# A Mamba stage on one core: the product with C for two states in one VectorE operation, and a ring of six states

## The chip, the core and the metric

The kernel runs on one NeuronCore of a Trainium2 chip. The metric is the time of the whole program on the device in microseconds (us). TensorE (PE) multiplies matrices, VectorE (DVE) and ScalarE (ACT) work elementwise, GpSimd (POOL) does so too, and SyncE (SP) issues transfers. Each engine takes its instructions strictly in its own order and waits at semaphores.

## What is computed

The program is a chain of four layers of an audio model, each with a token mixer and a feed-forward part. The change touches the first mixer only: three Mamba layers one behind another, beside them a bidirectional LSTM, and a product that joins both. Per layer, with 16 states for each of 256 channels:

```python
dt = softplus(einsum(dt_in, dw) + db);  A = -exp(Alog)
def step(h, inp):
    dt_t, B_t, C_t, u_t = inp
    dA = exp(dt_t[..., None] * A)
    h = dA * h + (dt_t * u_t)[..., None] * B_t[:, None, :]
    y = einsum('bcn,bn->bc', h, C_t)
    return h, y
y = ys + u * Dp
y = y * silu(z)
m = layernorm(m + y @ wo.T)
```

There are 64 sequences of 33 positions. The LSTM has 33 steps over all of them, each of which needs the one before.

## The kernel before

Channels lie on the 128 partitions, in two halves; positions lie along the free axis. The work of a layer is cut into five items of 13, 13, 13, 13 and 12 sequences (429 or 396 positions), so there are 15 items, numbered j, and item j has 16 states, numbered k. A running number g = 16 j + k counts the 240 states. What one state costs each engine:

- ScalarE, `decay(g)`: two exponentials write dA for both halves into one of two PSUM buffers. It waits until scan g-2 is done (`h_ready`).
- GpSimd: one product dBu = du x B[k] for both halves into one of two buffers. It too waits for scan g-2. At k = 10 it waits also for `du_done` of the next item and `m_scaled` of item j-2.
- VectorE, `scan(g)`: one scan over 858 (or 792) elements gives the state h in a ring `hst` of HR = 5 slots. Then `weigh(g)`, in place: h times C[k], the same C for both halves.
- TensorE, `add(g)`: two products with the identity add the two halves of the weighed state into the sum `py` in PSUM. It waits for `weighed`. A slot of the ring is free for scan g when add g-5 is done.
- SyncE loads B and C for two states at a time (four slots each), from rows that an earlier step wrote to memory. The slot of C is free when both states of the pair have been weighed.

All else of the stage is laid into this loop at fixed k, in a written order for each engine, and no engine can pass an instruction of its own list:

- TensorE, at g: first `add(g-1)`, then what belongs to k. k = 0, 1: the two delta projections of item j+1. k = 2 and 6: LSTM gates; k = 14: those of the next item's first step. k = 3, 5, 7, 8, 11: the projections of item j+2. k = 12 and 15: `back(j-1)`, three products for the centred output, and the average of its square for the norm. The second of these needs ScalarE's square, made in the next item at k = 0.
- ScalarE, at g: first `decay(g)`. k = 0 and 2: square and copy for the norm of item j-2, and the copy `var` of the average. k = 2, 6, 10: the LSTM gates (`lstm_gates`, last output `cz`); k = 3, 7, 11: tanh of the cell. k = 3, 4, 5: absolute value `e`, `pos`, exponential and series of softplus for item j+1. k = 7: logarithms, with a table load on either side; k = 11: the silus, with two table loads; k = 14: copy of the projected rows `xd`.
- VectorE, at g: `scan(g)`, `weigh(g-1)`. k = 1, 5, 9: three small operations of an LSTM cell (`lstm_c`); k = 2, 6, 10: one more (`lstm_h`). k = 1: `gate(j-1)`, the finished sum of the last item times silu(z). k = 8: `soften(j+1)`, four operations, and `back(j-2)`, one.

The LSTM steps lie in items 0 to 10, three in each. In item 0 the order differs a little, as the first items are prepared ahead of the loop.

Of the kernel before, what the change touches and what calls it, by code (L numbers as in the profile page):

```python
# [9 lines left out]
ALU = mybir.AluOpType  # L10
# [371 lines left out]
NL, DST, DCV, DIN, DTR, H2 = 3, 16, 4, 256, 32, 64  # L382
# [13 lines left out]
NI = NL * NSC  # L396
LAST = NI - NSC
BG, NBS = 2, 4
NGR = DST // BG
HR = 5  # L400
SER_A, SER_B, SER_C = 0.5673937377696069, -0.44049436669574327, 0.8059644831764592
PER_ITEM = 3
LSTM_ITEMS = S // PER_ITEM
# [2 lines left out]
def item(j):  # L406

    l, c = j // NSC, j % NSC
    return l, c * SCW, SEQS[c] * S
# [7 lines left out]
def mamba_lstm(nc, cst, w_dram, cw_dram, lstm_dram, xn, m, hT, norm):  # L417

    with ExitStack() as ctx:
        def sb(name, shape, dt=F32):  # L420
            return sbuf(nc, ctx, name, shape, dt)
# [26 lines left out]
        Cs = sb("Cs", [128, NBS, BG, SCW])  # L448
        dBu = sb("dBu", [128, 2, 2 * SCW])
        hst = sb("hst", [128, HR, 2 * SCW])  # L450
        wih = sb("wih", [128, 4, 2, H2])
# [94 lines left out]
        def _(pe):  # L546
            def mm(out, weight, moving, **kw):
                return nc.tensor.matmul(out, weight, moving, **kw)  # L548
# [122 lines left out]
            def add(g):  # L671
# [11 lines left out]
                for h in range(2):  # L683
                    last = mm(py[:, h, 0:n], cst["ident"], hst[:, g % HR, h * n:h * n + n], start=False, stop=(k == DST - 1))
                last.then_inc(y_added, 1)
# [246 lines left out]
        def _(dve):  # L932
            v = nc.vector
# [4 lines left out]
            def soften(j):  # L938
                l, at, n = item(j)
                dve.wait_ge(ser_ready, j + 1)  # L940
                t = ser[:, :, 0:n]
                v.scalar_tensor_tensor(out=t, in0=t, scalar=SER_C, in1=e[:, :, 0:n], op0=ALU.add, op1=ALU.mult).then_inc(ser_done, 1)
                dve.wait_ge(ln_ready, j + 1)
                dve.wait_ge(marked, j + 1)
                dve.wait_ge(ser_done, j + 1)
                v.copy_predicated(ln[:, :, 0:n], small[:, :, 0:n], t).then_inc(patched, 1)
                dve.wait_ge(patched, j + 1)
                dve.wait_ge(d_read, 2 * j + 2)
                v.tensor_tensor(dt[:, j % 2, :, 0:n], pos[:, :, 0:n], ln[:, :, 0:n], ALU.add).then_inc(dt_done, 1)
                dve.wait_ge(dt_done, j + 1)  # L950
                dve.wait_ge(u_gated, j + 1)
                if j >= 2:
                    dve.wait_ge(dBu_ready, DST * (j - 1))
                v.tensor_tensor(du[:, j % 2, :, 0:n], dt[:, j % 2, :, 0:n], u[:, j % 2, :, 0:n], ALU.mult).then_inc(du_done, 1)

            def gate(j):
                l, at, n = item(j)
                dve.wait_ge(y_added, DST * (j + 1))
                dve.wait_ge(z_gated, j + 1)
                if j >= 1:  # L960
                    dve.wait_ge(cent_ready, j)
                v.tensor_tensor(yz[:, :, 0:n], sz[:, j % 3, :, 0:n], py[:, :, 0:n], ALU.mult).then_inc(y_gated, 1)

            def back(j):
                l, at, n = item(j)
                dve.wait_ge(rstd_ready, j + 1)
                dve.wait_ge(cent_kept, j + 1)
                v.scalar_tensor_tensor(out=m[:, at:at + n], in0=cent[:, 0:n], scalar=W(l, "g"), in1=rstd[:, 0:n],
                                       op0=ALU.mult, op1=ALU.mult).then_inc(m_scaled, 1)

            def lstm_c(t):
                dve.wait_ge(gated, t + 1)
                if t >= 1:
                    dve.wait_ge(tc_ready, t)
                    dve.wait_ge(c_ready, t)
                v.scalar_tensor_tensor(out=ig[:, :], in0=act3[:, 0, :], scalar=1.0, in1=cz[:, 0, :],
                                       op0=ALU.add, op1=ALU.mult).then_inc(prods_ready, 1)
                v.scalar_tensor_tensor(out=act3[:, 1, :], in0=act3[:, 1, :], scalar=1.0, in1=cz[:, 1, :],
                                       op0=ALU.add, op1=ALU.mult).then_inc(prods_ready, 1)
                dve.wait_ge(prods_ready, 2 * t + 2)  # L980
                v.scalar_tensor_tensor(out=cz[:, 1, :], in0=act3[:, 1, :], scalar=0.5, in1=ig[:, :],
                                       op0=ALU.mult, op1=ALU.add).then_inc(c_ready, 1)

            def lstm_h(t):
                dve.wait_ge(tc_ready, t + 1)
                if t >= 2:
                    dve.wait_ge(hs_kept, t - 1)
                v.scalar_tensor_tensor(out=hr[:, t % 2, :], in0=act3[:, 2, :], scalar=1.0, in1=tc[:, :],
                                       op0=ALU.add, op1=ALU.mult).then_inc(r_ready, 1)

            def fuse(c):
                l, at, n = item(LAST + c)
                dve.wait_ge(fused, c + 1)
                v.scalar_tensor_tensor(out=hT[:, at:at + n], in0=gate_ps[:, 0:n], scalar=fb[:, :], in1=hT[:, at:at + n],
                                       op0=ALU.add, op1=ALU.add).then_inc(fused_added, 1)

            def scan(g):
                j = g // DST
                l, at, n = item(j)
                if g >= HR:  # L1000
                    dve.wait_ge(y_added, g - HR + 1)
                dve.wait_ge(dBu_ready, g + 1)
                dve.wait_ge(dA_ready, g + 1)
                v.tensor_tensor_scan(hst[:, g % HR, 0:2 * n], dA[:, g % 2, 0:2 * n], dBu[:, g % 2, 0:2 * n], 0.0, ALU.mult,  # L1004
                                     ALU.add).then_inc(h_ready, 1)

            def weigh(g):
                j, k = g // DST, g % DST
                l, at, n = item(j)
                q = g // BG  # L1010
                dve.wait_ge(h_ready, g + 1)
                dve.wait_ge(c_loaded[q % NBS], 16 * (q // NBS + 1))
                h = hst[:, g % HR, 0:2 * n].rearrange("p (a n) -> p a n", a=2)
                v.tensor_tensor(h, h, Cs[:, q % NBS, k % BG, 0:n].unsqueeze(1).broadcast_to([128, 2, n]),  # L1014
                                ALU.mult).then_inc(weighed, 1)

            soften(0)
            for g in range(NI * DST):
                j, k = g // DST, g % DST
                scan(g)  # L1020
                if g >= 1:
                    weigh(g - 1)
                if j < LSTM_ITEMS:
                    if k in (1 if j else 2, 5, 9):
                        lstm_c(PER_ITEM * j + (k - 1) // 4)
                    if k in (2 if j else 3, 6, 10):
                        lstm_h(PER_ITEM * j + (k - 2) // 4)
                if j >= 1 and k == 1:
                    gate(j - 1)
                if k == 8:  # L1030
                    if j + 1 < NI:
                        soften(j + 1)
                    if j >= 2:
                        back(j - 2)
                if k == 15 and j >= LAST + 2:
                    fuse(j - LAST - 2)
            weigh(NI * DST - 1)
            back(NI - 2)
            gate(NI - 1)
            fuse(NSC - 2)  # L1040
# [1984 lines left out]
```

## Time and profile before

| | us |
|---|---|
| median of three runs | 2282.3 |
| lowest and highest run | 2278.98, 2282.41 |
| profiled execution | 2273.52 |
| its span | 2271.7 |
| VectorE busy in the span | 1630.8 |
| TensorE busy | 1853.4 |
| first scan starts | 52.80 |
| last operation of VectorE in the stage starts | 859.07 |

The profile's page gives shares over the whole span. The stage that the change touches is a little over a third of it, from about 53 to 860 us. How it runs is read from the busy times of single stretches, from the waits, and from the lists in order of time. In these lists an operation's recorded length can reach past the start of the next one on its engine, as their ends overlap. A matrix product of 32-bit numbers appears as two records.

### The profile page before, as it was taken

The numbers are of one execution on the slowest core, as the hardware profiler recorded it, in microseconds if no ns is written. First come the engines' busy times: TensorE is split into PE (matmuls) and PEld (weight loads), VectorE is DVE, ScalarE is ACT, GpSimd is POOL, SyncE is SP. The second block draws the span as 40 slices with busy tenths as digits, with TensorE's granted clock in tenths as the row PEclk, the third lists the DMA queues.
The fourth block names the chain that finished last, engine by engine and source line by source line (L and its number), as shares of the span: only waits on it lengthen the run. The fifth ranks groups of instructions, "written<-read, shape, count | busy, mean of one in ns | idle before, by whom it ended". The sixth has DMA issues, their size and how long they took to land. (4 is left out here: it accounts for less than half of the span.)

```text
span 2271.7 us, 49503 instructions
## 1 busy us (share of the span) xinstructions
PE 1853.4 (82%) x19504; PEld 1398.8 (62%) x19504; DVE 1630.8 (72%) x2517; ACT 1312.8 (58%) x2645; POOL 1045.7 (46%) x812
## 2 busy tenths in 40 slices
PE   7888898888888776567838777889678699999998
PEld 5444444444433335455627677767677599999997
DVE  2999999999999984438583332145444489988997
ACT  5777777776776543023514333333365388888886
POOL 1777777776777760530006666600170033333333
PEclk9999999999999997567858998889799699999999
DMA  3544454444444421510127777610560231211000
GB/s 124 156 129 138 122 147 126 140 128 129 125 133 138 136 76 41 101 26 1 36 78 202 211 213 222 188 51 1 190 182 26 83 128 62 73 59 57 38 4 22
DMA packets 91866, 240.87 MB, mean 106 GB/s; under 512 B 16426, under 2 KB 39668, under 8 KB 89204
## 3 DMA queue, kind: packets, MB, share of 16 engines
q1 hardware_dynamic: 76612, 212.07, 30.7%
q0 software_dynamic: 9408, 18.93, 3.7%
q10 hardware_dynamic: 5616, 6.72, 0.9%
q8 instruction: 155, 2.54, 0.5%
q14 instruction: 75, 0.61, 0.1%
HBM read 222.36 MB, written 15.30 MB: 105 GB/s over the span
## 5 line engine op out<-in xcount | busy, mean ns | idle before, releaser
L1079 POOL TENSOR_TENSOR dBu<-du,Bs 128x858 f32<-128x858 f32 (+1 forms) x240 | 588.8, 2455 | 207.5 <-DVE hst L1004 93.8
L548 PE MATMUL py<-hst,ident 128*128 128x429 f32 (+1 forms) x960 | 416.2, 564 | 98.0 <-DVE hst L1014 97.5
L1004 DVE TENSOR_TENSOR_SCAN hst<-dA,dBu 128x858 f32<-128x858 f32 (+1 forms) x240 | 458.1, 1909 | 17.5 <-ACT dA L853 14.1
L853 ACT ACTIVATE dA<-dt,negA 128x416 f32<-128x416 f32 (+1 forms) x480 | 269.5, 597 | 178.7 <-DVE hst L1004 175.9
L548 PEld LDWEIGHTS py<-hst,ident 128*128 128x128 f32 x960 | 183.5, 202 | 295.7 <-DVE hst L1014 170.6
L2082 POOL DMA_INDIRECT xi<-token_rows,take x152 | 150.2, 988 | 371.7 <-issue 364.0
L2582 POOL TENSOR_TENSOR hm<-h,mw 128x264 f32<-128x264 f32 x128 | 90.6, 708 | 393.3 <-DVE h L2563 393.3
L2239 ACT ACTIVATE eh<-ph,wb 128x128 f32<-128x128 f32 x480 | 136.3, 371 | 202.9 <-PE ph L2119 138.4
L1014 DVE TENSOR_TENSOR hst<-hst,Cs 128x858 f32<-128x858 f32 (+1 forms) x240 | 246.9, 1029 | 0.0
L2460 PE MATMUL pg<-hs,wh 128*128 128x68 f16 x6144 | 218.5, 194 | 5.9 <-issue 5.9
L2460 PE MATMUL pg<-xm,wi 128*128 128x68 f16 x6144 | 214.5, 195 | 8.1 <-issue 5.2
L2460 PEld LDWEIGHTS pg<-xm,wi 128*128 128x128 f16 x6144 | 201.8, 98 | 14.2 <-ACT pg L2506 8.3
L2460 PEld LDWEIGHTS pg<-hs,wh 128*128 128x128 f16 x6144 | 204.1, 97 | 10.1 <-issue 6.4
L2185 DVE COPY yo<-po 128x128 f32<-128x128 f32 x152 | 43.7, 288 | 226.6 <-PE po L2129 116.8
L2119 PE MATMUL ph<-xT,wb 128*128 128x128 f32 x960 | 149.4, 305 | 64.5 <-DVE xT L2179 55.5
L2119 PEld LDWEIGHTS ph<-xT,wb 128*128 128x128 f32 x960 | 132.9, 214 | 75.7 <-DVE xT L2179 65.7
L2087 POOL DMA_INDIRECT expert_rows<-yo,give x120 | 121.5, 1013 | 89.5 <-DVE yo L2185 65.9
L2506 ACT ACTIVATE pg<-bz 128x1224 f32<-128x1224 f32 x128 | 153.0, 1196 | 6.3 <-PE pg L2455 2.3
L2129 PE MATMUL po<-wb,eh 128*128 128x128 f32 x960 | 137.6, 291 | 0.9 <-DVE yo L2185 0.9
L2129 PEld LDWEIGHTS po<-wb,eh 128*128 128x128 f32 x960 | 128.6, 208 | 1.1 <-DVE yo L2185 1.0
L2553 DVE TENSOR_TENSOR prod<-z 128x544 f32<-128x544 f32 x128 | 114.7, 896 | 16.3 <-ACT z L2516 16.3
L2515 ACT ACTIVATE z<-pg,scale 128x544 f32<-128x544 f32 x128 | 90.0, 703 | 22.7 <-PE pg L2460 22.7
(449 smaller groups left out, 3188.2 us busy)
## 6 DMA issues: line engine op xcount, KB each, us to landing
wb<-sf_w SPq DMA_DIRECT2D x96, 514.0 KB
Bs<-bc_rows SPq DMA_DIRECT2D x96, 429.0 KB, 4.7
Cs<-bc_rows SPq DMA_DIRECT2D x96, 429.0 KB, 3.6
mw<-route_weights SPq DMA_DIRECT2D x8, 2112.0 KB
wb<-gf_w SPq DMA_DIRECT2D x24, 514.0 KB
Bs<-bc_rows SPq DMA_DIRECT2D x24, 396.0 KB, 5.0
Cs<-bc_rows SPq DMA_DIRECT2D x24, 396.0 KB, 4.0
mb<-route_masks SPq DMA_DIRECT2D x8, 1088.0 KB, 5.6
```

Source lines behind the costliest of these rows:

```text
L548: return nc.tensor.matmul(out, weight, moving, **kw)
L853: last = a(o, by_seq(dt[:, j % 2, h, 0:n])[:, :, 1:S], ACT.Exp, scale=negA[:, l, h * DST + k:h * DST + k + 1])
L1004: v.tensor_tensor_scan(hst[:, g % HR, 0:2 * n], dA[:, g % 2, 0:2 * n], dBu[:, g % 2, 0:2 * n], 0.0, ALU.mult, ALU.add).then_inc(h_ready, 1)
L1014: v.tensor_tensor(h, h, Cs[:, q % NBS, k % BG, 0:n].unsqueeze(1).broadcast_to([128, 2, n]), ALU.mult).then_inc(weighed, 1)
L1079: g_.tensor_tensor(dBu[:, g % 2, 0:2 * n].rearrange("p (a n) -> p a n", a=2), du[:, j % 2, :, 0:n], Bs[:, q % NBS, k % BG, 0:n].unsqueeze( ...
L2082: pool.indirect_dma_start(xi[:, j % UN, :], None, xs, bass.IndirectOffsetOnAxis(ap=take[:, j:j + 1], axis=0)).then_inc(taken[j % UN][0], 16)
L2087: pool.indirect_dma_start(ys, bass.IndirectOffsetOnAxis(ap=give[:, d:d + 1], axis=0), yo[:, d % UN, :], None).then_inc(given[d % UN][0], 16)
L2119: last = nc.tensor.matmul(ph[:, j % 2, f * ST:(f + 1) * ST], wb[:, j % UN, f * 128:(f + 1) * 128], xT[:, j % UN, :], start=True, stop=True)
L2129: last = nc.tensor.matmul(po[:, j % 2, 0:D], eh[:, j % 3, f, :], wb[:, j % UN, F + f * D:F + (f + 1) * D], start=(f == 0), stop=(f == FC - 1))
L2239: last = nc.scalar.activation(eh[:, j % 3, f, :], ph[:, j % 2, f * ST:(f + 1) * ST], act_fn, bias=wb[:, j % UN, W1 + W2 + f:W1 + W2 + f + 1])
L2460: return nc.tensor.matmul(pg[q][:, bank, c:c + CB], (wh if u else wi)[:, wp, q * HE + e, GO[z_] * D:(GO[z_] + 1) * D], rhs, start=False, s ...
L2506: a(pg[q][:, :, 0:PERB * CB], bz[:, q, :, :], ACT.Copy).then_inc(seeded[q], 1)
```

## The change

`HR` becomes 6. `weigh` is called for even g only, with the number of the pair's first state, and multiplies two neighbouring slots of the ring in one operation of 2 x 2 x 429 elements, each state with its own C. It is issued behind the scan of g for the states g-2 and g-1. It waits until both scans are done, and counts both states as weighed at its end. The last pair follows behind the loop.

```diff
-HR = 5
+HR = 6
...
-                dve.wait_ge(h_ready, g + 1)
+                dve.wait_ge(h_ready, g + BG)
                 dve.wait_ge(c_loaded[q % NBS], 16 * (q // NBS + 1))
-                h = hst[:, g % HR, 0:2 * n].rearrange("p (a n) -> p a n", a=2)
-                v.tensor_tensor(h, h, Cs[:, q % NBS, k % BG, 0:n].unsqueeze(1).broadcast_to([128, 2, n]),
-                                ALU.mult).then_inc(weighed, 1)
+                h = hst[:, g % HR:g % HR + BG, 0:2 * n].rearrange("p k (a n) -> p k a n", a=2)
+                v.tensor_tensor(h, h, Cs[:, q % NBS, :, 0:n].unsqueeze(2).broadcast_to([128, BG, 2, n]),
+                                ALU.mult).then_inc(weighed, BG)
...
                 scan(g)
-                if g >= 1:
-                    weigh(g - 1)
+                if g >= BG and g % BG == 0:
+                    weigh(g - BG)
...
-            weigh(NI * DST - 1)
+            weigh(NI * DST - BG)
```

TensorE's `add`, with `pe.wait_ge(weighed, g + 1)`, the decay factors, dBu and all other orders stay as they are.

## Rows read from the trace of the kernel before

**Rows 1.** The page, part 1: busy time, share, instructions of each engine.
```profile
PE 1853.4 (82%) x19504; PEld 1398.8 (62%) x19504; DVE 1630.8 (72%) x2517; ACT 1312.8 (58%) x2645; POOL 1045.7 (46%) x812
```

**Rows 2.** Busy time in a stretch: stretch, length, engines, PE clock, DMA share, GB/s.
```profile
400.00:500.00 100.00, 86.21 (x328) 45.17 (x324) 98.63 (x92) 72.34 (x147) 74.55 (x31) 0.95 0.44 131
```

**Rows 3.** Waits, 60 to 800 us: who for whom, us in total, times, longest.
```profile
DVE hst L1004 <- ACT dA L853: 11.6, 21, 2.2
```

**Rows 4.** VectorE in order of time, item 7: start, length, operation [idle before].
```profile
427.98 1.94 DVE L1004 TENSOR_TENSOR_SCAN hst<-dA,dBu 128x858 f32<-128x858 f32 x1
...
433.58 0.22 DVE L976 SCALAR_TENSOR_TENSOR ig<-gate_ps,cz 128x64 f32<-128x64 f32 x1
433.71 0.22 DVE L978 SCALAR_TENSOR_TENSOR gate_ps<-gate_ps,cz 128x64 f32<-128x64 f32 x1
...
435.06 1.94 DVE L1004 TENSOR_TENSOR_SCAN hst<-dA,dBu 128x858 f32<-128x858 f32 x1
...
442.64 1.03 DVE L1014 TENSOR_TENSOR hst<-hst,Cs 128x858 f32<-128x858 f32 x1
443.59 1.94 DVE L1004 TENSOR_TENSOR_SCAN hst<-dA,dBu 128x858 f32<-128x858 f32 x1
...
446.39 0.22 DVE L976 SCALAR_TENSOR_TENSOR ig<-gate_ps,cz 128x64 f32<-128x64 f32 x1
...
453.13 1.94 DVE L1004 TENSOR_TENSOR_SCAN hst<-dA,dBu 128x858 f32<-128x858 f32 x1 [0.41 <-ACT dA L853]
...
460.90 1.94 DVE L1004 TENSOR_TENSOR_SCAN hst<-dA,dBu 128x858 f32<-128x858 f32 x1
...
470.42 1.95 DVE L1004 TENSOR_TENSOR_SCAN hst<-dA,dBu 128x858 f32<-128x858 f32 x1
...
481.62 1.94 DVE L1004 TENSOR_TENSOR_SCAN hst<-dA,dBu 128x858 f32<-128x858 f32 x1
```

**Rows 5.** TensorE in order of time, end of item 7.
```profile
471.97 1.54 PE L548 MATMUL side<-u,w 128*64 128x396 f32 x4
...
477.16 1.60 PE L548 MATMUL py<-hst,ident 128*128 128x429 f32 x4
...
480.60 1.14 PE L548 MATMUL gate_ps<-xn,wih 128*64 128x64 f32 x16
...
482.61 1.66 PE L548 MATMUL py<-hst,ident 128*128 128x429 f32 x4
484.11 0.88 PE L548 MATMUL side<-sq,avg 128*128 128x429 f32 x2
```

**Rows 6.** ScalarE in order of time, item 7.
```profile
431.38 0.53 ACT L810 ACTIVATE var<-side 128x429 f32<-128x429 f32 x1 [0.29 <-PE side L548]
...
432.75 1.14 ACT L853 ACTIVATE dA<-dt,negA 128x416 f32<-128x416 f32 x2
...
439.11 0.53 ACT L776 ACTIVATE e<-side 128x429 f32<-128x429 f32 x1 [0.48 <-PE side L548]
...
445.63 1.14 ACT L853 ACTIVATE dA<-dt,negA 128x416 f32<-128x416 f32 x2
...
464.59 0.26 ACT L835 ACTIVATE tc<-cz 128x64 f32<-128x64 f32 x1 [0.57 <-DVE cz L981]
...
469.15 1.14 ACT L853 ACTIVATE dA<-dt,negA 128x416 f32<-128x416 f32 x2
```

**Rows 7.** GpSimd in order of time, items 6 and 7.
```profile
407.61 1.71 POOL L1079 TENSOR_TENSOR dBu<-du,Bs 128x858 f32<-128x858 f32 x1 [6.16 <-DVE m L968]
...
440.01 2.59 POOL L1079 TENSOR_TENSOR dBu<-du,Bs 128x858 f32<-128x858 f32 x1 [0.50 <-DVE hst L1004]
```

**Rows 8.** ScalarE, then VectorE, in order of time, item 0.
```profile
66.06 0.53 ACT L776 ACTIVATE e<-side 128x429 f32<-128x429 f32 x1 [1.42 <-PE side L548]
...
69.11 1.95 DVE L1004 TENSOR_TENSOR_SCAN hst<-dA,dBu 128x858 f32<-128x858 f32 x1 [2.23 <-ACT dA L853]
```

**Rows 9.** VectorE in order of time, end of item 14.
```profile
845.63 0.98 DVE L962 TENSOR_TENSOR yz<-sz,py 128x792 f32<-128x792 f32 x1 [1.46 <-PE py L548]
```

## The prediction, made before the change was run

> **What bounds the kernel now.** The shares of busy time come first, and they mislead: over the whole span TensorE is busiest [rows 1]. The table by stretches is the view that counts. In the Mamba stage, from about 53 to 860 us, VectorE is busy 98.6 us of 100, TensorE 86, ScalarE 72 and GpSimd 75 [rows 2]. So there the stage is as long as VectorE's own list of work, and what is outside the stage is not touched by the change. The waits of VectorE in that stage are small: its scans waited for ScalarE's decay factors 11.6 us in all, 21 times [rows 3]. The lists in order of time of one item (item 7; the others look alike) show how near the other engines run behind. I call s0, s1, ... the start of the scans of states 0, 1, ... of an item, and lc the three small operations of an LSTM cell.
>
> **The part that is meant: one product for two states.** A product of one state is recorded at 1.03 us, but what it takes on VectorE is the distance from its start to the next start: 442.64 to 443.59, 0.95 us; scan and product together take 443.59 to 446.39, so a scan takes 1.85 us [rows 4]. Operations of 64 elements follow each other 0.13 us apart (433.58 to 433.71). Between 64 and 858 elements the step therefore grows by about 1.03 ns for each element, so the product of 1716 elements takes 0.95 + 858 x 1.03 ns = 1.83 us against 2 x 0.95 = 1.90. Saved: 0.07 us x 120 pairs = 8.4 us. The bounds are 0 (the trace has no product with four-level operands) and the most that a small step can be, 120 x 0.13 = 15.6 us; I take 8.4, from the slope. The Trainium skill, page "VectorE: DVE Perf Modes", section on the TRN2 errata, prices a 32-bit product of two tensors at (N + 151) cycles of 0.96 GHz, which is 1.05 us for 858 and by it an estimate of 0.157 us x 120 = 19 us saved; the record of 1.03 us agrees with it, the step does not, as the records overlap.
>
> **The ring of six** costs no time. It is needed as a pair must stay until the second add is done. Scan g now waits for the add of g-6 instead of g-5; the walk below never makes it late. The loads of C are released by the same pair as before (SP waits for both states of it already), so SP's queue, which holds the loads of B behind them, moves by under 1 us of the six states that it is ahead.
>
> **The part that moves: when a state reaches TensorE.** Before, state g-1 is multiplied right behind scan g. Now both g-2 and g-1 are multiplied behind scan g, g even, and TensorE learns of both at the end of the double product. An even state comes a scan and a product later. TensorE adds states in order, and its other work (average for the norm, delta projections, LSTM gates) is queued behind given adds. ScalarE waits for that work, in its own order, with the decay factors and LSTM gates behind it. So I walk one item with the steps of [rows 4 to 7], each engine taking its next instruction when it and its operands are free, and compare with item 7 as recorded (s0 427.98, s2 435.06, lc of state 5 446.39, s8 453.13, s9 460.90, s12 470.42, next s0 481.62: 53.64 us).
>
> (1) s0 to s2, before 7.08 us. After s0 (1.85) comes the double product of the last item's states 14 and 15; it ends 3.8 us after s0, where state 14 had been done at 0.1. TensorE comes to add 14 at 4.4: from the end of product (10,11) it has a projection, an add and the norm's products to do (471.97 to 477.16, 5.2 us), three more adds of 1.5 (482.61 to 484.11) and the LSTM gates of 2.0 (480.60 to 482.61), 11.7 us in the 11.1 that VectorE takes to the end of product (14,15). Add 14 lasts to 5.9 and the average behind it, recorded 0.88 us, to 6.8 (before: 484.11 - 481.62 + 0.88 = 3.4) [rows 5]. ScalarE's copy of it and the LSTM's gates behind it take 431.38 to 432.75 = 1.37 us [rows 6], so the gates are there at 8.2. VectorE would start lc at 1.85 + 1.83 + 1.85 = 5.53 and so waits 2.6 us. With lc and the gate (433.58 to 435.06, 1.48 us; the gate needs add 15, done at 7.7, hidden), s2 is at 9.7: +2.6.
> (2) s2 to lc of state 5, before 11.33. The double product of 0 and 1 ends 3.8 after s2; add 0 goes to 5.3, and only then comes the second delta projection, recorded 0.88: ScalarE's read of it starts at 6.25 and not at 439.11 - 435.06 = 4.05. Two decays, the exponential, the series and the LSTM gates follow in its order, 439.11 to 445.63 = 6.5 us: lc at 12.85, where VectorE would be ready at 11.2. +1.5. That such a late projection ends at VectorE is seen in item 0 of before: ScalarE's read waited 1.42 for TensorE at 66.06, and scan 5 then 2.23 us for its decay at 69.11 [rows 8].
> (3) lc to s8, before 6.74. ScalarE's decay 7, copy, two table loads, logarithms and decay 8 take from 445.63 to 453.13, 7.5 us, less about 0.3 that it waited for lc, and lc starts 0.1 to 0.2 behind their start: 7.1, and VectorE is ready at 6.2. +0.35.
> (4) s8 to s9, before 7.77: the softplus steps are as before, but two states are multiplied in front: 1.85 + 1.83 + 4.96 = 8.65, +0.9.
> (5) s9 to s12, before 9.52: one state's product less; ScalarE's silu block starts with its cell 0.65 earlier, at 464.59 - 0.65, and its end (decay 12, 469.15 + 1.14) sets s12: -0.65.
> (6) s12 to the next s0, before 11.20: four scans and two double products, 11.06: -0.15.
>
> The sum is +4.55 us an item. Ten items with LSTM steps (1 to 10): +46. Item 0 has no item before it, and its late projection is late already: +1. Items 11 to 14 have no LSTM. Their gate itself waits: add 14 from 3.8, average, add 15, end 7.7 against 5.5: +2.1. Scan 6 waits for decay 6 1.0; scan 8 waits 2.0 against 0.41 in the row of item 7, as the first projection (2.7 us, behind add 2) now also makes ScalarE late; (4) to (6) as above without the cell: +5 for each of 11 and 12. Item 13 projects nothing: +3. Item 14 has the late gate and its tail: the last gate waits behind two adds and not one (it waited 1.46 already [rows 9]): +3.5. Sum: 46 + 1 + 10 + 3 + 3.5 = 63.5.
>
> **GpSimd** makes dBu from the moment the scan two back is done. Recorded alone, beside a scan, it takes 1.71 us; begun beside a product 2.59 [rows 7], which is the rest of the product and 1.71. The Trainium skill, page "SBUF — State Buffer", section "Who interferes with whom", says that a VectorE operation with two SBUF inputs and a GpSimd one that reads SBUF exclude each other. By that rule, the trace agrees: a product that began 0.16 earlier and lasts 1.03 leaves 0.87, and 0.87 + 1.71 = 2.58. Behind an even scan the double product holds it until 1.92, so dBu is done at about 1.92 + 1.71 = 3.63, and the second scan from there wants it at 3.68: nothing or 0.2 us. Scan 10, which now follows scan 9 without a product, needs a dBu begun 0.2 after scan 9 started: hidden by lc with LSTM (0.53), 0.2 late without. I take 2.5 us in all, between 0 and 120 x 0.25 = 30. That makes +66.
>
> **Against its own time**: the profiled execution took 2273.5 us, span 2271.7; it would take 2339.5. The median of the runs is 8.8 above it, and I carry the difference over: 2282.3 + 66 = 2348.3, so 2348.
>
> **Rivals.**
> (a) Only the saving: TensorE and ScalarE take up the delay in their slack, and the time falls by 8.4 to 2273.9. For it: most decays waited for a scan, so ScalarE has air. Against it: in (1) the average is 3.4 us later and VectorE's lc had come 0.8 us behind its operands (432.75 to 433.58). It decides only if add 14 could be done within 1.8 us of s0, and its product starts after 1.85. 6 in 100.
> (b) One wait an item: the one in (1) stands, but the one in (2) and the longer one at s8 are covered, as the later s2 lets ScalarE run ahead. Then each item has +2.6 - 0.5: 15 x 2.1 = +31, 2313. Against it: (2) starts from s2 and TensorE's part of it can't start earlier. 20 in 100.
> (c) GpSimd as the second bound: each pair waits 0.25 us for dBu, or a double product begins just when dBu still holds the memory. +28 beside the rest: 2376. 12 in 100.
> (d) The walk's forecast, 2335 to 2362: 62 in 100.
>
> The range takes (b) in and most of what (c) adds: 2308 to 2370. A measurement of this kernel tells about 0.2% (4.6 us) from no change. Faster by more: 0.06; within: 0.03; slower: 0.91.
>
> **What would show it.** In the profile after: 120 products of 128x1716 with steps of 1.83; the stage some 64 us longer, its VectorE share down from 98.6 to about 91; a wait of 2 to 2.7 us for ScalarE's gates (cz) in front of the cell behind scan 1, and of 1.6 behind scan 5; in items 11 to 14 the gate (yz) waiting 2.1 for TensorE; scans 8 and 12 waiting about 1 us for dA; ScalarE's read of the second delta projection waiting near 2 us in every item (0.48 before it in the item walked). I am wrong if the waits behind scan 1 are under 1 us, or if the scans wait for dBu in most pairs.

## The result and the profile after

The median of eight runs is 2372.3 us against 2279.2 us before (also eight): 93 us more, ratio 1.0403, interval 1.0389 to 1.0418. Forecast were 2348 us and a range up to 2370, starting from a median of three runs of before, 2282.3. The sign and the place were right, the size was too small: 66 us foretold, 93 measured.

The profiled execution took 2380.7 us, span 2378.9, 107 us more than the one of before. From the first scan to the last operation of VectorE in the stage it is 53.10 to 956.36 = 903.3 us, before 52.80 to 859.07 = 806.3: 97.0 us. The other 10 us lie in stages that the change does not touch. In the profiles of all kernels here the rest behind the stage took 1412 to 1429 us, with no relation to the edits. So I explain the 97.

The page of after, its parts 1 and 5, answering to [rows 1], and the group of the single products on the page of before (busy us, mean ns of one | idle us before them):

```profile
PE 1871.9 (79%) x19504; PEld 1406.7 (59%) x19504; DVE 1627.3 (68%) x2397; ACT 1309.3 (55%) x2645; POOL 1051.2 (44%) x812
...
L1014 DVE TENSOR_TENSOR hst<-hst,Cs 128x1716 f32<-128x1716 f32 (+1 forms) x120 | 229.1, 1909 | 0.0
```

```profile
L1014 DVE TENSOR_TENSOR hst<-hst,Cs 128x858 f32<-128x858 f32 (+1 forms) x240 | 246.9, 1029 | 0.0
```

The table by stretches, answering to [rows 2] (stretch, length, PE, PEld, DVE, ACT and POOL busy, clock, DMA share, GB/s):

```profile
400.00:500.00 100.00, 84.68 (x329) 45.56 (x327) 87.22 (x71) 66.02 (x134) 67.33 (x30) 0.95 0.42 127
```

VectorE's waits in the stage, of after (who for whom, us in total, times, longest), answering to [rows 3]:

```profile
DVE hst L1004 <- ACT dA L853: 47.3, 39, 7.8
DVE ig L976 <- ACT cz L831: 44.6, 21, 3.1
DVE hT L994 <- PE gate_ps L548: 19.3, 5, 6.7
DVE yz L962 <- PE py L548: 15.7, 5, 5.3
```

These four came to 27.3 us before (14.1 for dA, 2.0 for cz, 9.7 for gate_ps, 1.5 for py) and come to 126.9 now. The growth of 99.6 us, less the 8 that the operation saves, is the longer stage to within 6 us. Item 7 of after in order of time, first VectorE, then ScalarE, then TensorE, to be read against [rows 4 to 6]:

```profile
461.90 1.98 DVE L1014 TENSOR_TENSOR hst<-hst,Cs 128x1716 f32<-128x1716 f32 x1
463.81 1.93 DVE L1004 TENSOR_TENSOR_SCAN hst<-dA,dBu 128x858 f32<-128x858 f32 x1
468.47 0.22 DVE L976 SCALAR_TENSOR_TENSOR ig<-gate_ps,cz 128x64 f32<-128x64 f32 x1 [2.73 <-ACT cz L831]
...
469.96 1.94 DVE L1004 TENSOR_TENSOR_SCAN hst<-dA,dBu 128x858 f32<-128x858 f32 x1
471.82 1.92 DVE L1014 TENSOR_TENSOR hst<-hst,Cs 128x1716 f32<-128x1716 f32 x1
473.65 0.22 DVE L988 SCALAR_TENSOR_TENSOR hr<-gate_ps,tc 128x64 f32<-128x64 f32 x1
...
483.95 0.22 DVE L976 SCALAR_TENSOR_TENSOR ig<-gate_ps,cz 128x64 f32<-128x64 f32 x1 [1.66 <-ACT cz L831]
...
491.57 1.95 DVE L1004 TENSOR_TENSOR_SCAN hst<-dA,dBu 128x858 f32<-128x858 f32 x1 [1.33 <-ACT dA L853]
```

```profile
467.09 0.53 ACT L810 ACTIVATE var<-side 128x429 f32<-128x429 f32 x1 [3.94 <-PE side L548]
...
477.30 0.53 ACT L776 ACTIVATE e<-side 128x429 f32<-128x429 f32 x1 [2.87 <-PE side L548]
```

```profile
464.67 1.66 PE L548 MATMUL py<-hst,ident 128*128 128x429 f32 x4
466.17 0.88 PE L548 MATMUL side<-sq,avg 128*128 128x429 f32 x2
```

The double product takes 471.82 to 473.65, 1.83 us, on VectorE. State 14's add stands at 464.67, 4.6 us behind s0 (460.07), and the average for the norm behind it. ScalarE waited 3.94 us for that average with the LSTM gates behind it, and VectorE 2.73 us for the gates. The same happens at the second delta projection (2.87 on ScalarE, then 1.66 on VectorE). These are the steps of the walk.

At the ends of the last items there is something that the walk did not have. VectorE, then TensorE, of after around the starts of items 13 and 14, and TensorE's granted clock in three stretches (last figures of a line: clock, DMA share, GB/s):

```profile
815.48 0.67 DVE L994 SCALAR_TENSOR_TENSOR hT<-gate_ps,fb,hT 128x429 f32<-128x429 f32 x1 [3.24 <-PE gate_ps L548]
...
825.42 1.05 DVE L962 TENSOR_TENSOR yz<-sz,py 128x858 f32<-128x858 f32 x1 [3.74 <-PE py L548]
...
885.41 1.05 DVE L962 TENSOR_TENSOR yz<-sz,py 128x858 f32<-128x858 f32 x1 [5.30 <-PE py L548]
...
928.02 1.81 DVE L1004 TENSOR_TENSOR_SCAN hst<-dA,dBu 128x792 f32<-128x792 f32 x1 [7.76 <-ACT dA L853]
...
937.48 0.66 DVE L994 SCALAR_TENSOR_TENSOR hT<-gate_ps,fb,hT 128x429 f32<-128x429 f32 x1 [4.24 <-PE gate_ps L548]
```

```profile
811.68 1.60 PE L548 MATMUL py<-hst,ident 128*128 128x429 f32 x4
813.12 0.88 PE L548 MATMUL gate_ps<-m,fw 128*128 128x429 f32 x2
813.84 1.60 PE L548 MATMUL gate_ps<-hs,fw 128*128 128x429 f32 x2
...
819.89 3.23 PE L548 MATMUL py<-hst,ident 128*128 128x429 f32 x4 [3.00 <-DVE hst L1014]
```

```profile
816.90:819.90 3.00, 0.01 (x1) 0.01 (x1) 3.00 (x3) 1.14 (x2) 1.76 (x1) 0.98 0.00 0
819.90:822.90 3.00, 3.00 (x4) 1.50 (x5) 1.79 (x1) 0.00 (x0) 2.92 (x2) 0.50 0.66 192
823.80:825.30 1.50, 1.50 (x6) 0.81 (x5) 0.00 (x0) 1.32 (x3) 0.00 (x0) 1.00 0.19 66
```

From item 12 on, `fuse`, the product that joins Mamba and LSTM, stands on TensorE at state 13 behind add 12, and VectorE's operation with its result ahead of the next s0. It comes late now (815.48, waited 3.24). And add 14 found TensorE idle for 3.0 us. Its clock fell from 0.98 to 0.50, that is to its level of 1.2 GHz, and the add took 3.0 us instead of 1.5. The gate behind it waited 3.74 and, an item later, 5.30 us; 2.1 were foretold.

An idle stretch of this length does not always do it. TensorE was idle for 3.06 us up to 842.02 as well, and then had 1.00 (first line below). It fell again in item 14, behind 3.74 us idle, where add 10 took 2.87 us instead of 1.5 (second line). The norm's average of item 13 stands behind that add, and with it, in ScalarE's order, the dA of scan 14.

```profile
842.00:845.00 3.00, 2.98 (x8) 1.43 (x8) 2.40 (x2) 2.99 (x5) 2.65 (x2) 1.00 0.66 178
...
918.60:921.20 2.60, 2.60 (x4) 1.37 (x5) 1.65 (x1) 0.00 (x0) 2.25 (x2) 0.53 0.00 0
```

### The profile page after: what moved, and what is told of

Read it like the earlier page. It is cut to its first block and busy times, and to the rows that moved or that the text cites. A ratio compares the mean times of both kernels' runs of the same rounds, so it can differ in the third digit from the quotient of the medians.

```text
span 2378.9 us, 49263 instructions
## 1 busy us (share of the span) xinstructions
PE 1871.9 (79%) x19504; PEld 1406.7 (59%) x19504; DVE 1627.3 (68%) x2397; ACT 1309.3 (55%) x2645; POOL 1051.2 (44%) x812
## 5 line engine op out<-in xcount | busy, mean ns | idle before, releaser
L1079 POOL TENSOR_TENSOR dBu<-du,Bs 128x858 f32<-128x858 f32 (+1 forms) x240 | 596.4, 2487 | 288.3 <-DVE hst L1004 150.4
L548 PE MATMUL py<-hst,ident 128*128 128x429 f32 (+1 forms) x960 | 432.7, 584 | 182.8 <-DVE hst L1014 182.8
L548 PEld LDWEIGHTS py<-hst,ident 128*128 128x128 f32 x960 | 192.1, 211 | 387.5 <-DVE hst L1014 237.8
L1014 DVE TENSOR_TENSOR hst<-hst,Cs 128x1716 f32<-128x1716 f32 (+1 forms) x120 | 229.1, 1909 | 0.0
```

Of the source, the lines that this page charges most:

```text
L1014: v.tensor_tensor(h, h, Cs[:, q % NBS, :, 0:n].unsqueeze(2).broadcast_to([128, BG, 2, n]), ALU.mult).then_inc(weighed, BG)
L1079: g_.tensor_tensor(dBu[:, g % 2, 0:2 * n].rearrange("p (a n) -> p a n", a=2), du[:, j % 2, :, 0:n], Bs[:, q % NBS, k % BG, 0:n].unsqueeze( ...
```

## Experiments

All ratios are against the kernel before, run on the same chip in turns with it. Two theories stood at first. The one of the prediction: TensorE gets the even states late, and what stands behind them is passed on to ScalarE and back to VectorE. The rival: the double operation itself, or what it does to GpSimd.

**The ring alone.** `HR = 6` in the kernel before.

> The kernel before with a ring of six states and nothing else. Theory (late states): the ring has no part in the loss, ratio to before 1.000, within 0.002, and item 7 again 53.6 us. Rival (the ring's larger stride or place in memory slows VectorE or GpSimd): part of the 93 us shows here, ratio 1.005 or more.

2279.2 us, ratio 0.9991 (0.9976 to 1.0006). The ring costs nothing.

**Late states alone.** The kernel before with the ring of six, and one wait of TensorE changed:

```diff
             def add(g):
...
-                pe.wait_ge(weighed, g + 1)
+                pe.wait_ge(weighed, g + 2 - g % 2)
```

> The kernel before with a ring of six; VectorE's order and its single products are untouched, but TensorE's add of an even state waits until the odd state behind it is weighed too. So even states reach TensorE a scan and a product later, and VectorE, ScalarE and GpSimd have their old lists and their old rhythm. Theory of the late states: each item's waits for the LSTM gates behind scans 1 and 5 come back, each about 0.9 us shorter than in the changed kernel, as a single product ends the pair: 1.5 to 3 us an item and 10 or more at the last items, 2310 to 2335 us, ratio 1.013 to 1.024. Rival (the uneven rhythm of VectorE's list, and GpSimd's share of the memory, are what costs): ratio under 1.003.

2339.3 us, ratio 1.0217 (1.0186 to 1.0248), above the expected size. VectorE has its old list, with single products, and the waits come back all the same. Its waits, in the order as above:

```profile
DVE hst L1004 <- ACT dA L853: 26.6, 28, 6.4
DVE ig L976 <- ACT cz L831: 24.2, 20, 2.1
DVE hT L994 <- PE gate_ps L548: 16.5, 5, 6.7
DVE yz L962 <- PE py L548: 10.7, 5, 3.1
```

One wait of TensorE is worth 50 us here, over half of the loss, though the pair is ready 0.88 us sooner behind its scan than in the change.

**The change without late states.** What of the rest is the operation or the rhythm of VectorE's list? In the next two, the adds read the normed input and wait only for scan g+1, so the weighed states are left out of the sum. The second is the twin, from the kernel before with a ring of six. In both, a scan also waits until its slot's old state has been weighed, as the adds no longer tell it.

```diff
             def add(g):
...
-                pe.wait_ge(weighed, g + 1)
+                pe.wait_ge(h_ready, min(g + 2, NI * DST))
...
-                    last = mm(py[:, h, 0:n], cst["ident"], hst[:, g % HR, h * n:h * n + n], start=False, stop=(k == DST - 1))
+                    last = mm(py[:, h, 0:n], cst["ident"], xn[:, 0:n], start=False, stop=(k == DST - 1))
```

> The changed kernel in which TensorE's adds read the normed input instead of the weighed state and wait only until scan g+1 is done (this leaves the weighed states out of the sum; the double products are still made). VectorE's list is that of the change, TensorE is never late. Theory that late states are the whole loss: as fast as its twin from the kernel before or 7 us faster. Theory that a second part is the uneven rhythm of VectorE's list against ScalarE's two long blocks (scan 8 wanted 1.0 us sooner behind scan 5, scan 12 as much behind scan 9): waits for dA of about 1 us at each of scans 8 and 12, so some 20 to 30 us slower than its twin, less the 7 saved: 2285 to 2305 us.

> The twin: the kernel before (ring of six) with the same adds, which read the normed input and wait until scan g+1 is done (the weighed states are left out of the sum; the single products are still made). Both theories: 2270 to 2282 us, ratio 0.996 to 1.001, as TensorE was hardly waited for before; item 7 at 53.6 us.

The changed list takes 2298.0 us (ratio 1.0066, 1.0042 to 1.0091), its twin 2288.9 (1.0035, 1.0016 to 1.0053), somewhat above what was expected of it. Between them are 9 us by the medians and 12.0 by the stages of their profiles (825.6 and 813.6), where the change itself costs 93 and 97. So some 84 us of the loss hang on when TensorE gets the states; the list alone is still slower by about 10 and not faster by 8. The slowest run of the twin, 2293.5, is faster than the fastest with the changed list, 2295.9. The waits of VectorE with the changed list:

```profile
DVE hst L1005 <- ACT dA L853: 27.8, 32, 2.0
DVE ig L976 <- ACT cz L831: 8.9, 8, 1.7
DVE hst L1005 <- POOL dBu L1080: 6.7, 20, 2.1
```

and of the twin:

```profile
DVE hst L1005 <- ACT dA L853: 18.5, 27, 4.2
...
DVE ig L976 <- ACT cz L831: 5.1, 7, 0.9
```

The rhythm is a real second part, but a small one. ScalarE's two long blocks meet a list that wants scans 8 and 12 sooner behind scans 5 and 9. And GpSimd is late for 20 scans, where the twin waited for dBu only at the start (2.1 us): 4.6 us more.

**One projection at a time.** In the change, TensorE makes the norm's average ahead of add 14; or the second delta projection ahead of add 0.

```diff
+                if k == 15 and j >= 1 and j < NI - 1:
+                    back(j - 1, 15)
                 if g >= 1:
                     add(g - 1)
```

> The changed kernel, but TensorE makes the norm's average (state 15's place) ahead of add 14 instead of behind it. Theory: the wait of 2.6 us for ScalarE's gates behind scan 1 goes in items 2 to 10; in its place the gate waits for add 15, 0.8 to 1.4 us, so 1.2 to 1.8 us an item are gained, and some 0.7 in each of items 11 to 14: 2350 to 2360 us, ratio 1.031 to 1.036. The wait behind scan 5 stays at 1.6. Rival (GpSimd or the operation): no change from 2372.

```diff
+                if k == 1 and j + 1 < NI:
+                    delta(j + 1, 1)
                 if g >= 1:
                     add(g - 1)
```

> The changed kernel, but TensorE makes the second delta projection (state 1's place) ahead of add 0. Theory: ScalarE's wait for it (2.87 us in item 7) falls under 0.5, and with it the waits of VectorE at scan 5 (0.9), behind scan 5 (1.7) and partly at scan 8: 2 to 2.5 us an item in items 1 to 13, 2340 to 2350 us, ratio 1.027 to 1.031. The wait of 2.7 behind scan 1 stays. Rival (GpSimd or the operation): no change from 2372.

The average: 2364.5, ratio 1.0372 (1.0355 to 1.0390), a gain of some 7 us where 12 to 22 were expected. The wait for the gates behind scan 1 fell from about 2.6 to between 0.8 and 1.7 us in items 2 to 10, but then the gate waited for add 15, 14 times and 17.3 us in all (15.7 in 5 before the edit). The projection: 2375.0, ratio 1.0425 (1.0401 to 1.0449): nothing, where 22 to 32 were expected. The wait behind scan 5 went as foretold, and scan 8 took its place: from s6 to s8 item 8 took 8.27 us, in the change 6.85. The logarithms ahead of decay 8 stand behind a copy of the first projection of item j+2, and that projection stands on TensorE behind add 2. So the late adds hold at least three things in each item, the average, the second delta projection and this one. With one of them freed, VectorE waits for the next.

**TensorE's order turned as a whole.** Side work first, then the adds of a pair; and with the gate one scan later.

```diff
-                if g >= 1:
-                    add(g - 1)
                 if k in (0, 1) and j + 1 < NI:
...
+                if g >= BG and g % BG == 0:
+                    add(g - 2)
+                    add(g - 1)
```

> The changed kernel; TensorE does what belongs to g first and then, for even g, the adds of g-2 and g-1. VectorE, ScalarE and GpSimd as in the changed kernel. Theory (the loss is TensorE's other work standing behind adds that wait for the double product, and ScalarE behind that work): nearly all of the 93 us goes. What stays is the gate at state 1, which waits for adds 14 and 15 (3.8 + 3.0 us behind s0 against 6.1 with LSTM, 5.5 without): 0.8 to 1.4 us an item; so 2280 to 2295 us, ratio 1.000 to 1.007, item 7 at 53.5 to 55. Rival (the pair of waits for GpSimd's dBu, or the double operation, costs on VectorE): the loss stays above 40 us.

> As the run with the adds behind, and VectorE's gate of the last item moved behind scan 2, ahead of the double product. Theory: the last wait for TensorE goes, and the saving of the operation is left, 7 us: 2268 to 2278 us, ratio 0.995 to 0.999. Rival: as above.

> The kernel before, with TensorE's other work at g ahead of add g-1 and nothing else: what the reordering alone is worth without the change. Theory: the kernel before has hardly a wait for TensorE's work, so ratio 0.998 to 1.001; its gate at state 1 may come a little later.

The first takes 2369.9 us (1.0391, 1.0353 to 1.0429), the second 2342.6 (1.0270, 1.0245 to 1.0296), the kernel before with the same turn 2280.4 (1.0005, 0.9986 to 1.0024). The expectation of the first two fell: I had thought of TensorE's other work as waiting only for the adds. TensorE's waits and ScalarE's of the first of them:

```profile
PEld gate_ps L548 <- DVE hr L990: 48.4, 10, 4.9
...
ACT u L749 <- PE side L548: 30.9, 11, 4.1
```

The LSTM step at state 2 needs `hr`, which VectorE makes behind the double product. TensorE now stands there with free adds behind it, and the projection of item j+2 comes later still. In the kernel before, with a product after every scan, either order does.

**ScalarE's blocks.** Decay 8 ahead of the logarithms, decay 12 ahead of the silus; on the last kernel, and on the kernel before.

```diff
+                if k == 7:
+                    decay(g + 1)
                 if k == 7 and (j + 1 < NI or j >= 2):
                     logs(j + 1 if j + 1 < NI else None, j - 2 if j >= 2 else None)
```

> The run with the adds behind and the gate later, and on ScalarE the decay factors of state 8 ahead of the logarithms (two table loads) and those of state 12 ahead of the silus (two table loads). If the 60 us left in that run come from the rhythm (two scans running, so scan 8 starts 5.5 us after scan 5 ends and not 6.5, and scan 12 so after scan 9, while ScalarE's blocks take as long as ever), the waits of scan 8 (3.3 us in item 7) and scan 12 (0.7) go: 4 us in each of some 13 items, 2285 to 2300 us, ratio 1.003 to 1.009. If they come from a projection that is late on TensorE, they move to the softplus steps behind scan 8 and the gain is under 25 us.

> The kernel before with the decay factors of states 8 and 12 made ahead of ScalarE's two blocks with table loads, nothing else. Its waits for dA are 14 us in all, most of them at scans 8 and 12: 2266 to 2275 us, ratio 0.994 to 0.998. If VectorE only waits elsewhere instead, 1.000.

On the change with the turned order: 2317.6 us, ratio 1.0131 (1.0100 to 1.0161), over 1% less than without. The waits for dA fell from 54.8 to 8.4 us, and 18.8 for cz and 10.2 for py are left. That is less than I expected of it, but it is the nearest that the double product came. On the kernel before: ratio 1.0013 (0.9996 to 1.0031), nothing gained. Scans 8 and 12 no longer wait (s6 to s8 5.72 us in item 7, before 6.21), but s12 to s14 takes 6.85 and not 5.60: the block delays the factors behind it. No version beat the kernel before.

**GpSimd and the memory.** Ring of six, and two single products in the place of the double one; and the double product right behind its own second scan.

```diff
-                if g >= 1:
-                    weigh(g - 1)
+                if g >= BG and g % BG == 0:
+                    weigh(g - 2)
+                    weigh(g - 1)
```

> Ring of six, and behind each even scan two single products of 858 elements in place of one of 1716: the order of the change without its operation. Theory (TensorE gets the states late): most of the loss stays. The even state is there 0.9 us earlier than in the changed kernel, so two waits an item (for the LSTM gates behind scans 1 and 5) are each about 0.9 us shorter, and the products cost 7 us more: 2340 to 2365 us, ratio 1.027 to 1.038. Rival (the double operation itself is slow, or holds GpSimd off the memory): back to within 10 us of before, ratio under 1.005.

```diff
-                if g >= BG and g % BG == 0:
-                    weigh(g - BG)
+                if g % BG == BG - 1:
+                    weigh(g - BG + 1)
```

> The changed kernel, but each double product stands right behind its own second scan (scans 0, 1, product of 0 and 1, scans 2, 3, ...), a scan earlier than in the change, TensorE's order unchanged. Theory of the late states: TensorE has the pair 1.9 us earlier, the waits for its work go, and a double product that must wait for its own scan costs 0.1 to 0.3 us: 2285 to 2310 us, ratio 1.003 to 1.014. Second mechanism, seen in the run with two single products (a second product stood 1.7 us longer while GpSimd made dBu): here dBu and the double product wait for the same scan; where GpSimd is first, VectorE waits for all of its 1.7 us, which would add up to 120 x 1.7 = 200 us: 2400 us or more, with double products of 3.6 us in the list.

The two single products take 2442.6 us (1.0710, 1.0692 to 1.0727), far worse than any theory said. VectorE and GpSimd of it:

```profile
484.26 3.55 DVE L1014 TENSOR_TENSOR hst<-hst,Cs 128x858 f32<-128x858 f32 x2
487.74 3.77 DVE L1004 TENSOR_TENSOR_SCAN hst<-dA,dBu 128x858 f32<-128x858 f32 x2
```

```profile
482.58 4.32 POOL L1081 TENSOR_TENSOR dBu<-du,Bs 128x858 f32<-128x858 f32 x2 [2.97 <-DVE hst L1004]
```

Two products take 484.26 to 487.74, 3.5 us, and 1.98 where no dBu is waiting (465.60 to 467.58). The longest single one is recorded at 2.87 us, and the mean over all 240 is 1.74, before 1.03. The 0.71 us between, 240 times, are 170 us, and the stage is 166.5 us longer than before (972.8). The even scan has released a dBu; it waits behind the first product, comes in between the two and runs its 1.7 us, and the second product stands meanwhile. One operation leaves no such gap: fused, the pair takes 1.83 to 1.90. Here is the true merit of the fusion, in an order that the kernel before doesn't have.

The double product behind its own scan takes 2390.2 us (1.0470, 1.0440 to 1.0499), near the second mechanism's 2400 and far from the 2285 to 2310 of the late states alone. VectorE of it:

```profile
477.37 3.65 DVE L1014 TENSOR_TENSOR hst<-hst,Cs 128x1716 f32<-128x1716 f32 x1
...
484.80 2.02 DVE L1014 TENSOR_TENSOR hst<-hst,Cs 128x1716 f32<-128x1716 f32 x1
```

and the group of the double products on its page, with two of VectorE's waits:

```profile
L1014 DVE TENSOR_TENSOR hst<-hst,Cs 128x1716 f32<-128x1716 f32 (+1 forms) x120 | 331.8, 2765 | 11.2 <-DVE hst L1004 0.4
...
DVE hst L1004 <- ACT dA L853: 12.0, 18, 2.2
DVE ig L976 <- ACT cz L831: 0.5, 2, 0.3
```

Both wait for the same scan. Where GpSimd has the memory first, the product takes 3.65 us, where not, 2.02. Its records sum to 331.8 us against 229.1 in the change, which is 103 us. The stage is only 18 us longer than in the change (921.0 us). The four waits came to 25.7 us (12.0 for dA, 0.5 for cz, 9.7 for gate_ps, 3.5 for py) and not 126.9, so 101 us of waiting are gone; the earlier release and the slower list of VectorE both have a part in that. On the other side each product starts 2.02 us behind the start of its own scan, and not the 1.85 of a product that was ready: 20 us in 120. 103 + 20 - 101 are 22 us, for the 18 of the stage.

**TensorE's clock.** The change, with four products of weight zero ahead of add 14 of items 12 and 13. VectorE fills their tile of zeros ahead of the loop.

```diff
+                if k == 15 and j in (12, 13):
+                    for _ in range(4):
+                        mm(py[:, 0, 0:item(j)[2]], zero[:, :], xn[:, 0:item(j)[2]], start=False, stop=False)
                 if g >= 1:
                     add(g - 1)
```

> The changed kernel with four products with zero weights (they add nothing to the sum) on TensorE ahead of add 14 in items 12 and 13, where it had stood idle for 3 us. Theory: TensorE's clock fell to half because of that idle stretch (granted 0.50 while add 14 took 3.0 us instead of 1.5); filled, add 14 takes 1.5 us at clock 1.0, and the gate at state 1 of item 13 waits about 2.2 us instead of 3.7, that of item 14 about 3.5 instead of 5.3. The whole falls by 3 us, too little to be told by time alone. If the clock isn't the cause, both waits stay.

2376.1 us, ratio 1.0380 (1.0337 to 1.0423), not to be told from the change. TensorE and the two gates:

```profile
813.07 3.04 PE L549 MATMUL py<-xn,zero 128*128 128x429 f32 x8
816.24 1.71 PE L549 MATMUL py<-hst,ident 128*128 128x429 f32 x4
```

```profile
820.15 1.05 DVE L967 TENSOR_TENSOR yz<-sz,py 128x858 f32<-128x858 f32 x1 [2.11 <-PE py L549]
...
878.76 1.05 DVE L967 TENSOR_TENSOR yz<-sz,py 128x858 f32<-128x858 f32 x1 [2.25 <-PE py L549]
```

Add 14 takes 1.54 us again (816.24 to 817.78), and the gates wait 2.11 and 2.25 instead of 3.74 and 5.30 (2.2 and 3.5 were expected). The clock was the cause of the 1.6 and 3.1 us between. Not all of it was won: scan 11 of item 14 then waited 3.09 us instead of 1.40, and the stage is 4.5 us shorter (898.8).

## Why the prediction was right in kind and too small

- **The saving**: 8.4 us foretold, some 8.6 measured, by two differences that cancel. The double product takes 1.83 us behind one scan, but 1.90 behind two scans in a row (461.90 to 463.81), and 1.85 in the mean of those of 1716 elements that are followed at once. The single ones took 0.97 in such a mean and not 0.95, as a few of them took up to 1.48. That saves 0.08 us in each of 96 pairs and 0.05 in the 24 shorter ones.
- **The ring, the loads of C**: no cost, shown for the ring.
- **The walk, (1) to (6)**: items 1 to 10 took 587.1 us against 534.2, so +53 for +46 foretold. In item 8: s0 to s2 9.48 (foretold 9.7), s2 to lc 12.68 (12.85), lc to s8 7.38 (7.1), s8 to s9 8.38 (8.65), s9 to s12 8.98 (8.87), s12 to the next s0 11.14 (11.06). Most of the 7 us that are missing are in items 1, 7 and 9 (60.2, 60.5 and 58.3 us). In item 7 s2 to lc took 14.0: add 0 and the second projection ran at a granted clock of 0.69, so ScalarE's read of it began 7.3 us behind s2 and not 6.25:

```profile
473.80:477.00 3.20, 3.20 (x6) 1.61 (x7) 3.20 (x3) 0.51 (x2) 2.70 (x2) 0.69 0.69 205
```

- **Item 0**: +1.3, foretold 1. **Item 11**: +5.9, foretold 5.
- **Items 12 to 14**, where it failed: +5 for item 12, +3 for item 13 ("Item 13 projects nothing") and +3.5 for item 14 ("the late gate and its tail") are 11.5 together. They took 10.5, 7.4 and 18.9 us more than before, 36.8 together. The 25 us between are most of the 31 between the 66 foretold and the 97 measured; items 1 to 10 have 7 more. The walk was made for item 7 and carried over to items where the order has `fuse` behind add 12, with a wait of VectorE of its own (3.24, 2.11 and 4.24 us). It took TensorE at full clock, which TensorE lost behind some of its idle stretches: the gates waited 3.74 and 5.30 instead of 2.1, and scan 8 of item 12 waited 3.87 instead of 2.0, as add 2 took 2.92 us (771.66 to 774.58) at a granted clock of 0.56. And it gave the last item a single late gate, where ScalarE passes the norm of item 13 through in the same item. There each step waits for TensorE (with add 10 at a clock of 0.53), and scan 14 waited 7.76 us for its dA, 2.25 before, as this line of before shows:

```profile
836.86 1.81 DVE L1004 TENSOR_TENSOR_SCAN hst<-dA,dBu 128x792 f32<-128x792 f32 x1 [2.25 <-ACT dA L853]
```

- **GpSimd**: 2.5 us taken, some 2.0 found. Beside the first scan, 2.1 us as before, VectorE stood for 0.04 to 0.36 us ahead of 16 scans of the states 0, 4, 10 and 14, too short for most of them to be counted in the list of waits. In item 13 dBu ended at 855.02 and scan 10 started at 855.11, 0.36 us late; 0.2 was foretold for it. The mechanism was right that a product holds GpSimd off, but it costs the other way round too, as the two runs above show. That the double product of the change has the memory first, since it waits for nothing when the scan in front ends, fits its 1.83 us beside the 3.65 of the run where it waits for that scan.
- **The rivals**: (a) and (b) are out, as the waits behind scans 1 and 5 both stood. (c) is out, with 2.0 us in the place of 28. Of the tests named for the walk those of the LSTM items held: the gates waited 2.73 and 1.66 in item 7, scans 8 and 12 about 1. Those of the whole did not: the stage is 97 us longer and not 64, VectorE's share fell to 87.2 in the stretch where 91 was foretold, and the last two gates waited 3.74 and 5.30.

What stays open: how the 84 us of late release divide between the places where an item is held could not be had by freeing one of them, as the next takes over. Late release cost 50 us under the old list of VectorE and some 84 under the new one; how the 34 divide between the 0.88 us that a pair is later and the new rhythm is not shown. Nor is it shown why TensorE's clock fell after some idle stretches of about 3 us and not after others.

## What to carry to other kernels

When two operations are joined, ask when the first of them gives its result to the next engine. Here 8 us of fixed cost were bought with one scan and one product of delay for every other state, and an engine that takes its list in order passed that on to everything behind it. A slack read in one item holds for items with the same order only: walk the last items too, and count VectorE's waits there one by one. Between two products on VectorE that share a memory path with GpSimd, GpSimd comes in; look at what is waiting before parting or moving them.

## What the runs showed that I had not expected

- A GpSimd product released during a VectorE product runs between it and the next one: two products of 858 elements took 3.5 us instead of 1.98, and beside the ring nothing but the place of the products in VectorE's order differs from the kernel before. The Trainium skill, page "SBUF — State Buffer", section "Who interferes with whom", has it that the port pair which VectorE and GpSimd share is an exclusive lock, and that issue order decides who blocks. By that rule VectorE stands for what is left of one dBu, and the trace agrees: 1.5 us more, beside the 1.71 of a dBu.
- TensorE, idle for 3.0 us up to 819.9, was granted 0.50 for the next 3 us, and 1.00 from 823.8 on; after 3.06 us idle up to 842.0 it had 1.00. An engine that is not the bound becomes it in the moment in which it should catch up: 1.6 and 3.1 us at two places, both gone with products of weight zero in front.
